# Softmax denominators summed on GpSimd for 12 of 13 key tiles, and FP4 group scales kept in PSUM

**Profiler page.** The page is one execution under the profiler, slowest core; times in us unless marked ns, Lnnn a source line. Parts: engine busy times, 40 slices in busy tenths (PEclk is TensorE's granted clock), DMA queues, the critical chain, the costliest instruction groups (busy, mean ns, idle before and its releaser), DMA issues. The chain is left out here.

```text
span 742.3 us, 9707 instructions; the slowest of 8 cores (730.6 to 742.3 us)
## 1 busy us (share of the span) xinstructions
PE 653.8 (88%) x3212; PEld 536.0 (72%) x3212; DVE 583.3 (79%) x997; ACT 346.6 (47%) x632; POOL 358.2 (48%) x319
## 2 busy tenths in 40 slices
PE   5889789988945899999999999999998866799997
PEld 5888677766832577777777777777776645699996
DVE  2489799999867788898888888888854488977665
ACT  3332023223320577777777777777784321222221
POOL 1026656544361444544444445555552552776652
PEclk9999899998975899999999999999998987899999
DMA  8869987786559966655655555666032000000001
GB/s 230 230 185 218 253 221 219 276 257 242 217 201 218 199 142 141 139 120 120 129 129 129 122 130 123 137 141 142 2 114 71 1 0 1 0 1 1 1 2 58
DMA packets 63413, 97.63 MB, mean 132 GB/s; under 512 B 6017, under 2 KB 43010, under 8 KB 63362
## 3 DMA queue, kind: packets, MB, share of 16 engines
q1 hardware_dynamic: 61138, 88.34, 47.2%
q0 software_dynamic: 2224, 8.65, 4.3%
HBM read 64.92 MB, written 32.00 MB: 131 GB/s over the span
## 5 line engine op out<-in xcount | busy, mean ns | idle before, releaser
L827 ACT ACTIVATE att_p_hi<-att_s_bank 128x512 fp32r<-128x512 f32 x208 | 124.7, 600 | 104.2 <-PE att_s_bank L735 101.4
L860 DVE TENSOR_TENSOR att_p_lo<-att_s_bank,att_p_hi 128x512 fp32r<-128x512 f32 x208 | 140.8, 677 | 13.5 <-ACT att_s_bank L829 12.0
L665 POOL TENSOR_TENSOR att_acc<-att_acc,att_p_hi 128x512 f32<-128x512 f32 x96 | 123.2, 1283 | 41.5 <-ACT att_p_hi L827 37.0
L869 DVE TENSOR_REDUCE att_pmax<-att_c_bank 128x1 f32<-128x512 f32 x192 | 129.2, 677 | 13.3 <-PE att_c_bank L776 11.8
L829 ACT ACTIVATE att_s_bank<-att_s_bank 128x512 f32<-128x512 f32 x208 | 124.8, 600 | 0.0
L776 PE MATMUL att_c_bank<-att_key_b,att_query_c 128*128 128x512 f32 x192 | 81.6, 432 | 19.0 <-DMA att_query_c<-dram_q_parts 11.5
L734 PE MATMUL att_s_bank<-att_query_a,att_key_a 128*128 128x512 f32 x208 | 86.4, 415 | 7.3 <-DMA att_query_b<-att_nmax_rows 7.2
L303 POOL TENSOR_TENSOR proj_a<-proj_a,proj_magic 128x1024 f32<-128x1024 f32 (+1 forms) x19 | 39.9, 2100 | 109.2 <-DVE proj_magic L473 109.2
L661 POOL TENSOR_TENSOR att_acc<-att_p_hi 128x512 f32<-128x512 f32 x16 | 20.6, 1289 | 131.5 <-issue 104.4
L735 PE MATMUL att_s_bank<-att_query_b,att_key_b 128*128 128x512 f32 x208 | 82.6, 397 | 0.0
L755 PE MATMUL att_l_bank<-att_p_lo,att_val 128*66 128x512 f32 x208 | 82.0, 394 | 0.0
(11 more groups left out here) (216 smaller groups left out, 1548.0 us busy)
## 6 DMA issues: line engine op xcount, KB each, us to landing
dram_v_parts<-proj_stage SPq DMA_DIRECT2D x26, 512.0 KB, 3.8
att_val<-dram_v_parts SPq DMA_DIRECT2D x16, 832.0 KB, 8.8
att_key_a<-dram_k_parts SPq DMA_DIRECT2D x32, 400.5 KB, 7.2
dram_k_parts<-proj_stage SPq DMA_DIRECT2D x24, 400.0 KB, 6.4
att_key_b<-dram_k_parts SPq DMA_DIRECT2D x16, 400.5 KB, 4.8
proj_a<-in_w_gate_up POOLq DMA_DIRECT2D x11, 512.0 KB, 7.1
dram_q_parts<-proj_stage SPq DMA_DIRECT2D x8, 512.0 KB, 2.8
att_query_a<-dram_q_parts SPq DMA_DIRECT2D x32, 128.0 KB, 7.2
```

What stands on the lines that cost most here:

```text
L665: nc.gpsimd.tensor_tensor(acc[h % 2][:], acc[h % 2][:], p_hi[e % HI_RING][:].bitcast(F32), ALU.add).then_inc(summed, 1)
L827: nc.scalar.activation(p_hi[e % HI_RING][:], s_bank[e % S_RING][:], ACT.Exp, scale=DH ** -0.5).then_inc(hi_made, 1)
L860: nc.vector.tensor_tensor(p_lo[e % LO_RING][:], s_bank[e % S_RING][:], p_hi[e % HI_RING][:].bitcast(F32), ALU.subtract).then_inc(lo_made, 1)
L869: nc.vector.tensor_reduce(pmax[h % 2][:, qt, c:c + 1], bank[:], AX.X, ALU.max).then_inc(c_freed, 1)
```

**Old kernel.**

| | before |
|---|---|
| time, median of 3 | 742.0 us (741.9 to 743.09) |
| profiled execution | 744.1 us, span 742.3 us |
| TensorE, VectorE busy | 653.8 us (88%), 583.3 us (79%) |
| ScalarE, GpSimd busy | 346.6 us (47%), 358.2 us (48%) |
| matmuls with `sum_only` | 80 of 3,212 |
| a GpSimd add of a tile | 1,283 ns |
| first GpSimd add of successive heads | 385.94, 405.80, 425.67 us |
| TensorE idle before projection matmuls, until VectorE's `proj_stage` | 11.4 us (L491) and 2.5 us (L489) |
| ScalarE idle before L404, until a store of `proj_stage` | 58.1 us |

**Task.**

```python
def fp4_quant_dequant(x):                      # groups of 16 along the last axis
    scale = jnp.maximum(jnp.max(jnp.abs(xb), axis=-1, keepdims=True) / 6.0, 1e-12)
    xn = xb / scale
    idx = jnp.searchsorted(_MID, jnp.abs(xn))
    return (_GRID[idx] * jnp.sign(xn) * scale).reshape(shape)
...
qw, kw, vw = (heads of 64: layernorm(x) @ Wq + bq, ctx @ Wk + bk, ctx @ Wv + bv)
a = softmax(einsum('bmhd,bnhd->bhmn', qw, kw) / sqrt(64))     # 16 heads, 1601 keys
x = x + einsum('bhmn,bnhd->bmhd', a, vw) @ Wo + bo
x = x + fp4_linear(silu(gate) * up, w_down)                   # FFN of 1408, on layernorm(x)
```

**Modification.** GpSimd sums 12 tiles of each head (9 of the last one), and the matmul with `sum_only` stays for 1 tile (4 in the last head). The bias of the head before is added after tile 8's sum instead of after the last sum. In the projection stage `peak` and `inv` become three slices of one PSUM tile, and one of the two banks for turning x gives way to it.

```diff
-        ST, OB, TB = 4, 6, 2
+        ST, OB, TB = 4, 6, 1
...
-        peak = m.sb("peak", [P, WIDE // GROUP])
-        inv = m.sb("inv", [P, WIDE // GROUP])
...
+        peak = m.ps("peak", [P, 3, WIDE // GROUP])
...
-                    ins = nc.vector.tensor_scalar(scale, peak[:, 0:g], 1.0 / FP4_MAX, SCALE_MIN, ALU.mult, ALU.max)
+                    ins = nc.vector.tensor_scalar(scale, peak[:, 0, 0:g], 1.0 / FP4_MAX, SCALE_MIN, ALU.mult, ALU.max)
                 elif k == 2:
-                    ins = nc.vector.reciprocal(inv[:, 0:g], scale)
+                    ins = nc.vector.reciprocal(peak[:, 1, 0:g], scale)
                 elif k == 3:
-                    ins = nc.vector.tensor_scalar(peak[:, 0:g], inv[:, 0:g], SHRINK, None, ALU.mult)
+                    ins = nc.vector.tensor_scalar(peak[:, 2, 0:g], peak[:, 1, 0:g], SHRINK, None, ALU.mult)
...
-    POOLED = 8
+    def pooled(h):
+        return KT - 1 if h < HEADS - 1 else KT - 4
+
     def summed_by(h, t):
-        return POOLED * h + max(t + 1, 2)
+        return sum(pooled(i) for i in range(h)) + max(t + 1, 2)
...
-                for t in range(1, POOLED):
+                for t in range(1, pooled(h)):
...
-                if h > 0:
-                    add_bias(h - 1)
+                    if h > 0 and t == OUT_AT + 3:
+                        add_bias(h - 1)
...
-                if t >= POOLED:
+                if t >= pooled(h):
                     nc.tensor.matmul(l_bank[0:ROW, :], sum_only[:], p_hi[e % HI_RING][:], start=False, stop=False)
```

More of the change, by code:

```diff
@@ L457, in quant @@
                 if k == 0:
-                    ins = nc.vector.tensor_reduce(peak[:, 0:g], blocks, AX.X, ALU.max, apply_absolute_value=True)
+                    ins = nc.vector.tensor_reduce(peak[:, 0, 0:g], blocks, AX.X, ALU.max, apply_absolute_value=True)
                 elif k == 1:
-                    ins = nc.vector.tensor_scalar(scale, peak[:, 0:g], 1.0 / FP4_MAX, SCALE_MIN, ALU.mult, ALU.max)
+                    ins = nc.vector.tensor_scalar(scale, peak[:, 0, 0:g], 1.0 / FP4_MAX, SCALE_MIN, ALU.mult, ALU.max)
                 elif k == 2:
-                    ins = nc.vector.reciprocal(inv[:, 0:g], scale)
+                    ins = nc.vector.reciprocal(peak[:, 1, 0:g], scale)
                 elif k == 3:
-                    ins = nc.vector.tensor_scalar(peak[:, 0:g], inv[:, 0:g], SHRINK, None, ALU.mult)
+                    ins = nc.vector.tensor_scalar(peak[:, 2, 0:g], peak[:, 1, 0:g], SHRINK, None, ALU.mult)
                 elif k == 4:
                     ins = nc.vector.tensor_tensor(blocks, blocks,
-                                                  peak[:, 0:g].unsqueeze(2).to_broadcast([P, g, GROUP]), ALU.mult)
+                                                  peak[:, 2, 0:g].unsqueeze(2).to_broadcast([P, g, GROUP]), ALU.mult)
                 elif k == 5:
@@ L769, in shared @@
                     pe.wait_ge(l_copied, h + 1)
-                    pe.wait_ge(summed, summed_by(h, POOLED - 1))
+                    pe.wait_ge(summed, summed_by(h, pooled(h) - 1))
                 if use >= C_RING:
@@ L823, in exponent @@
                     act.wait_ge(lo_weighed, before + 1)
-                    if before % KT < POOLED:
+                    if before % KT < pooled(before // KT):
                         act.wait_ge(summed, summed_by(*divmod(before, KT)))
```

**After the run.** Run time went down by 2.4%.

The changed kernel takes 724.82 us (median of 4, 722.74 to 725.8), against 742.2 us of the kernel before in the same session. The ratio is 0.9761, with a 95% interval of 0.9739 to 0.9783: 17.7 us less, 16.1 to 19.4. Executions in which one die ran at a lower clock are left out of all times and ratios here.

What follows compares the result with a forecast made beforehand. The prediction took TensorE to bound the attention, with VectorE close behind. From 742 us it took 11 us for the attention and 3 us for the projection, giving 728 us, range 720 to 736.

Steps and rivals of the forecast that it cites:

- the projection's term: Projection stage: VectorE's freed time shortens TensorE's waits for evictions, 13.9 us in all; counted as 3 us of gain.
- TensorE sets the pace of the attention, and a matmul costs the distance between starts, 0.23 us, and not its length of 0.39: Attention: TensorE is busy 49.26 of 50 us; 61 matmuls removed at 0.22 to 0.23 us each are 14 us.
- VectorE, close behind, lets only 0.7 us a head through, 11 us in all: Attention: of 0.92 us a head taken off TensorE, 0.7 us was counted as gain, about 11 us.
- VectorE becomes the limit in the tiles that lose a matmul: Attention: VectorE needs 1.20 us a tile, TensorE about 1.15 us for a tile of five matmuls.
- GpSimd's four more sums a head find an engine that is half idle: Attention: four more adds of 1.28 us a head; GpSimd busy 23.12 of 50 us, sums wanted five tiles into next head.
- The group scales in PSUM free some 25 us of VectorE: Projection stage: 64-element steps of 1,198 and 892 ns, thought mostly waiting, expected at about 0.3 us from PSUM.
- The single bank for turning x costs up to 2 us: Projection stage: giving up one of two banks for turning x costs up to 2 us of the freed time's gain.
- The way to slower, 747 us: GpSimd's adds lengthen VectorE's operations, cancelling the attention's gain, and TensorE waits at each turned block of x; slower: chance 0.04.

**Why the prediction held, and where its terms were off.**

The main cause of the 17.7 us is 61 matmuls less on TensorE, which sets the pace of the attention, at 0.23 us each: 14 us. With these matmuls put back and all the rest of the change kept, the attention took 319.9 us on the median core, as before the change; without them it takes 306.1 us. The prediction of 728 us, with a range of 720 to 736, holds the 724.8 us that were measured, but two of its terms were mis-sized, and that the projection's term came out in spite of one of them is partly luck.

- *TensorE sets the pace of the attention, and a matmul costs the distance between starts, 0.23 us, and not its length of 0.39.* Right. A head fell from 19.86 to 18.93 us when it lost four matmuls; the change of the attention alone took 729.06 us, 14.7 us less than before (13.5 to 15.9). By the recorded length it would have been 24 us.
- *VectorE, close behind, lets only 0.7 us a head through, 11 us in all.* This term was too small: 0.93 us a head came through, 13.7 us. The step that failed is that VectorE becomes the limit in the tiles that lose a matmul. Tile by tile its 1.20 us are indeed more than TensorE's 1.15, but two tiles in each head still have six matmuls and 1.38 us of TensorE (one with a second low part, one with the sum that stayed), and over six tiles the two engines took 7.17 and 7.16 us after the change. What VectorE lost was idle time: its waits for the score matmuls of a later head fell from 0.73 to 0.40 us a head, its wait where a head's result is joined is 0.15 us shorter, and gaps between its operations closed, such as starts 0.78 and 0.73 us apart in one head before, where 0.60 is its pace now. TensorE waited for VectorE 0.36 us a head, before as after.
- *GpSimd's four more sums a head find an engine that is half idle.* Right. With the added sums left out as well as the matmuls the attention took 306.4 us, against 306.1 us with the sums, and VectorE's operations took 671 ns in both. The Trainium skill says, in "SBUF — State Buffer", section "SBUF: two separate sides", that VectorE and GpSimd take a shared pair of ports as an exclusive lock when VectorE's operation is in a 2-port mode or has two SBUF inputs. By that rule these operations, whose inputs are one PSUM bank or a PSUM and an SBUF tile, would not be held, and the trace agrees: 671 ns with GpSimd busy 38.95 of 50 us.
- *The group scales in PSUM free some 25 us of VectorE.* Right. The two small steps fell from 34.4 to 8.2 us; 1.4 us of it came back in the step that masks exponent bits (11.8 to 13.2 us).
- *The single bank for turning x costs up to 2 us.* Too small: alone it made the kernel 5.4 us slower (3.3 to 7.4) and the projection of the values, in which x is turned, 4.0 us longer. The step that failed is the wait: TensorE waits not for the one operation that frees the bank, but for all that VectorE has in front of it.
- *The projection part is worth 3 us at the end.* The size is right, and partly by luck. With the new projection stage the projection of the values took 81.2 to 82.9 us on the median core in four kernels, against 85.6 us before; by the whole kernel's time the part is 1.0 us alone (not separable from nothing), 3 us from the attention alone to the whole change, and 3.9 us with the matmuls put back. The bank cost more than was counted, and the scales in PSUM gave more, about 6.3 us on top of the single bank. Against the bank's wait of 4.02 us stand TensorE's wait for the normalised x, which the prediction did not price (4.6 to 1.7 us, median of the cores), and its wait of 2.9 us for VectorE's evictions there, which went to nothing on seven of eight cores. Its larger wait for evictions, in the projection of the keys, stayed (11.4 us before, 10.1 us after).
- *The way to slower, 747 us: GpSimd's sums lengthen VectorE's operations and TensorE waits at each turned block.* The first half did not happen. The second half is real, for one block of the four (4.02 us), and was paid for by the scales in PSUM; one bank without them took 747.8 us against 743.4 us.

**What to carry to other kernels.**

Where one engine runs without gaps, price a removed instruction at the distance between starts, and before taking a discount for the engine close behind, add up its pace over a whole period, dear and cheap tiles together, and not over the cheapest tile. Work moved to an engine that is half idle can be free when its result is wanted late: 61 sums of 1.29 us went to GpSimd without a trace in the length of the attention. A buffer given up is priced by how far its consumer lags behind other work in its own order, and not by the consumer's own instruction: a bank that is freed by an operation of 0.68 us cost 4.0 us in its stage and 5.4 us (3.3 to 7.4) in the kernel. And where the time of the slowest core scatters more than the effect, measure the stage on every core: there an effect of 3 us was clear that the whole time did not show.

**What the runs showed of the hardware.**

In the projection stage before the change a step of VectorE on 64 elements in SBUF took up to 2.36 us while GpSimd's operations of 2.4 us ran, and 195 ns at best. A long one ends when the GpSimd operation beside it does (50.42 + 2.38 = 52.80 us, 51.02 + 1.83 = 52.85 us):

```profile
50.42 2.38 POOL L305 TENSOR_TENSOR kept_gu_grid<-proj_a,proj_magic 128x1024 bf16<-128x1024 f32 x1
...
51.02 1.83 DVE L464 TENSOR_SCALAR proj_peak<-proj_inv 128x64 f32<-128x64 f32 x1
```

With an operand in PSUM both small steps took 194 to 233 ns, every time. The reciprocal beside it took 535 to 556 ns with both operands in SBUF, and never waited. The Trainium skill's "VectorE: DVE Perf Modes", sections "The perf-mode tier table" and "Why PSUM operands drop a tier", has `tensor_scalar` on fp32 in SBUF in a 2x mode that uses both read ports, and says that a PSUM operand rules that mode out. Together with the lock on the shared ports the traces agree with this: up to 2.36 us in SBUF beside a GpSimd operation, at most 233 ns with PSUM. The wait does not vanish altogether: the first step that has no operand in PSUM took up to 1,118 ns after the change, where its longest had been 696 ns.
